# Two heads side by side in the row halves of the array, scores accumulated from key differences, exponentials over two banks

### What is the reference?

```python
# layer 0
qkv = einsum('oc,bcn->bon', w_qkv, x)                       # 8 heads of 64 channels each
attn = softmax(einsum('bhdn,bhdm->bhnm', q, k) * 64**-0.5)  # 1024 x 1024 for each head
out = einsum('bhnm,bhdm->bhdn', attn, v)
out = einsum('oc,bcn->bon', w_proj, out)
x = group_norm(out, 8 groups) * gamma + beta + x
# layer 1
h = group_norm(x, 8 groups) * norm_w + norm_b
q, k, v = split(einsum('oc,bcn->bon', qkv_w, h) + qkv_b)
h = attention(q, k, v)                                      # as above
x = x + einsum('oc,bcn->bon', proj_w, h) + proj_b
```

### What was edited?

The two heads of a pair are now worked on at the same time: head 0 lives in rows 0 to 63 of `q_hi`, `q_lo`, `k_hi`, `k_lo`, `k_step` and head 1 in rows 64 to 127, and head 1 runs four tiles behind head 0 (`LAG`). A step `S` takes one score tile of each head, in matmuls of 64 rows issued alternately for the two heads into two neighbouring banks. A score bank is no longer started anew for each tile: its first tile (`mt` 0 or 1) is made with `start` and the fourth pass `k_shift` x `q_shift`; each later tile adds the scores of `k_step`, the key block minus the key block two before it. The rest of the keys, `k_lo`, and `k_step` are made by three or four subtractions for each half (`split_keys`). The DMA copies of q and k between row halves are gone. The maxima are also made in matmuls of 64 rows, in most steps one of each head, and read by one reduction over two banks. Each exponential instruction covers two banks (both heads), and the ring of `p_f32` stays at eight tiles. The next pair's products now fill one `g_bank` in place of two, and the weighted values are added one tile at a time, seven steps behind the scores.

```diff
+LAG = 4
...
+TURN_STEPS = {(0, 0): 16, (0, 1): 26, (1, 0): 32, (1, 1): 42, (2, 0): 48, (2, 1): 55, (3, 0): 64}
+QK_STEPS = {2: 2, 0: 4, 3: 6, 1: 8}
+V_STEPS = {(1, 0): 12, (1, 1): 14, (2, 0): 28, (2, 1): 30, (3, 0): 44, (3, 1): 50}
...
+    def heads_at(S):
+        return [h for h in range(2) if 0 <= S - LAG * h < TILES]
+    def place(S, h):
+        return MT * h + (S - LAG * h) % MT
...
+    OPEN_GROUPS = [((i % 2, (0, 0, i)),) for i in range(MT)]
+    EARLY_GROUPS = [((0, (1, 0, i)), (1, (1, 0, i + 1))) for i in (0, 2)]
+    step_groups = {S: [] for S in range(STEPS)}
+    for S in range(2):
+        step_groups[S].append(((0, (1, 0, 4 + 2 * S)), (1, (1, 0, 5 + 2 * S))))
+    for S in range(2, 6):
+        step_groups[S].append(((0, (0, 1, 2 * S - 4)), (1, (0, 1, 2 * S - 3))))
+    for S in range(4, 6):
+        step_groups[S].append(((0, (1, 1, 2 * S - 8)), (1, (1, 1, 2 * S - 7))))
+    for S in range(6, 8 * 7 + 2):
+        group = []
+        if S < 8 * 7 - 2:
+            group.append((0, (0, 2 + (S - 6) // MT, (S - 6) % MT)))
+        group.append((1, (1, 1, S - 2)) if S < 10 else (1, (1, 2 + (S - 10) // MT, (S - 10) % MT)))
+        step_groups[S].append(tuple(group))
+    groups = []
     for L in range(LAYERS):
-        for part in range(2):
-            maxima += [("max", L, 0, 0, nt, mh) for nt, mh in OPEN_MAXIMA[part]]
-            maxima += [("shift", L, 0, 0, part)]
-        for p in range(PAIRS):
-            for q, h in ((p, 1), (p + 1, 0)):
-                if q < PAIRS:
-                    maxima += [("max", L, q, h, nt, mh) for mh in range(2) for nt in range(MT)] + [("shift", L, q, h, 0)]
...
+    SHIFT_AT = {2 + 4 * j: ((0, (j + 1) // 2) if j % 2 else (1, j // 2)) for j in range(UNITS - 1)}
+    SHIFTS = {(0, 0): 0, **{at: n + 1 for n, at in enumerate(SHIFT_AT.values())}}
+    DIVIDE_AT = {10 + 4 * u: u for u in range(UNITS - 2)}
+    DIVIDE_AT[66] = UNITS - 2
+    SUMS = {S: (2 * (S - 7), 2 * (S - 7) + 1) for S in range(7, 63)}
...
+    PRE, POST = {S: [] for S in range(STEPS)}, {S: [] for S in range(STEPS)}
+    EVICT = {S: [] for S in range(STEPS)}
+    EVICT_LATE = {S: [] for S in range(STEPS)}
+    def deal_item(it, size, S):
+        POST[S].append((it, 0, size // 2))
+        PRE[S + 1].append((it, size // 2, size))
+        EVICT_LATE[S + 1].append(it)
+    for p in range(PAIRS - 1):
+        for b, S in QK_STEPS.items():
+            deal_item(("qk", p + 1, b), 3 * CT, 2 * MT * p + S)
+    for (p, half), S in V_STEPS.items():
+        deal_item(("v", p, half), 4 * 3 * CT, S)
+    for (p, half), S in TURN_STEPS.items():
+        POST[S].append((("turn", p, half), 0, 1))
...
-        q_a = sb("q_a", [P, 2, 2, N], F16)
-        q_b = sb("q_b", [P, 2, 2, N], F16)
-        k_a = sb("k_a", [P, 2, 2, N], F16)
-        k_b = sb("k_b", [P, 2, 2, N], F16)
+        q_hi = sb("q_hi", [P, 2, N], F16)
+        q_lo = sb("q_lo", [P, 2, N], F16)
+        k_hi = sb("k_hi", [P, 2, N], F16)
+        k_lo = sb("k_lo", [P, 2, N], F16)
+        k_step = sb("k_step", [P, 2, N], F16)
+        k_f32 = sb("k_f32", [P, N], F32)
+        k_gap = sb("k_gap", [P, COLS], F32)
+        q_shift = sb("q_shift", [P, COLS], F16)
...
-        s_bank = [bank("s_bank0"), bank("s_bank1")]
-        o_bank = [bank("o_bank0"), bank("o_bank1")]
-        m_bank = [bank("m_bank0"), bank("m_bank1"), o_bank[1]]
...
+        s_bank = [two_banks("s_bank0"), two_banks("s_bank1")]
+        m_bank = two_banks("m_bank")
+        o_bank, g_bank = bank("o_bank"), bank("g_bank")
+        s_of = [[s_bank[a][:, h, :] for h in range(2)] for a in range(2)]
...
-            def copy_q(L, p, h):
-                sp.dma_start(q_a[own(1 - h), p % 2, h, :], q_a[own(h), p % 2, h, :]).then_inc(q_copied[h], 16)
...
-            def copy_k(L, p, h):
-                sp.dma_start(k_b[own(h), p % 2, h, :], k_a[own(h), p % 2, h, :]).then_inc(k_copied[h], 16)
...
+            def place_shift(L, at):
+                h = at[0]
+                sp.wait_ge(shift_read, L * UNITS + SHIFTS[at] + 1)
+                row = q_shift[h * HALF:h * HALF + 1, :].rearrange("o (a n) -> o a n", a=QT)
+                sp.dma_start(row, shift_rows[0:QT, h, :]).then_inc(shift_placed[h], 16)
...
-            def maximum(item):
-                what, L, p, h, *rest = item
-                n = MAX_INDEX[item]
-                if MAX_WAIT[n] is not None:
-                    pe.wait_ge(max_read, MAX_WAIT[n] + 1)
-                m = m_bank[MAX_BANK[n]]
-                if what == "shift":
-                    pe.wait_ge(rows_joined, SHIFTS[item] + 1)
-                    pe.transpose(m[:, 0:P], full_rows, ident).then_inc(max_made, 1)
-                else:
-                    nt, mh = rest
-                    pe.matmul(m[:, :], q_a[:, p % 2, h, nt * P:(nt + 1) * P], k_a[:, p % 2, h, half_cols(mh)],
-                              start=True, stop=True).then_inc(max_made, 1)
+            def maxima(L, group):
+                n = READ_INDEX[L, group]
+                if GROUP_WAIT[n] is not None:
+                    pe.wait_ge(max_read, GROUP_WAIT[n])
+                for b, (h, u, i) in group:
+                    p, nt, mh = u // 2, QT * (u % 2) + i % QT, i // QT
+                    if p and h == 0 and i % QT == 0 and (i == 0 or u % 2 == 0):
+                        pe.wait_ge(g_high, INDEX["qk", L, p, 1 if u % 2 else 3 if i else 0] + 1)
+                    last = pe.matmul(m_of[b], q_hi[own(h), p % 2, nt * P:(nt + 1) * P], k_hi[own(h), p % 2, half_cols(mh)],
+                                     start=True, stop=True)
+                last.then_inc(max_made, 1)
...
-            def scores(L, T):
-                p, h, nh, mt = T // SLOTS, (T % SLOTS) // (NH * MT), (T // MT) % NH, T % MT
-                st, s, G = p % 2, s_bank[T % 2], L * ATT + T
-                if T == 0:
-                    pe.wait_ge(open_low, (L + 1) * LOWS)
-                if T == 1:
+            def passes(L, S, h):
+                T = S - LAG * h
+                n, mt = T // MT, T % MT
+                st, rows, keys, cols = n // 2 % 2, own(h), slice(mt * P, (mt + 1) * P), half_cols(n % 2)
+                qh, ql = q_hi[rows, st, cols], q_lo[rows, st, cols]
+                first = mt < 2
+                high = (k_hi if first else k_step)[rows, st, keys]
+                three = [(high, qh, first), (high, ql, False), (k_lo[rows, st, keys], qh, False)]
+                return three + ([(k_shift[rows, :], q_shift[rows, :], False)] if first else [])
+            def scores(L, S):
+                if S == 0:
+                    pe.wait_ge(open_low, L + 1)
+                    pe.wait_ge(open_act, L * ACTS + OPEN_ACT[L]["whole", K1] + 1)
+                    pe.wait_ge(open_rest, L * RESTS + OPEN_REST["k0"] + 1)
+                if S == 1:
                     pe.wait_ge(open_act, (L + 1) * ACTS)
-                if G >= 2:
-                    pe.wait_ge(p_made, G - 1)
-                if T % (NH * MT) == 0:
-                    pe.wait_ge(shift_placed[h], 16 * (L * PAIRS + p + 1))
-                for g, t in ((0, 0), (1, 0 if p else QK_FIRST[0] - 1)):
-                    if T % SLOTS == t:
-                        pe.wait_ge(q_copied[g], 16 * (L * PAIRS + p + 1))
-                        pe.wait_ge(k_copied[g], 16 * (L * PAIRS + p + 1))
-                if T == MT:
-                    pe.wait_ge(late_shift_placed, 16 * (L + 1))
-                    pe.wait_ge(late_q_copied, 16 * (L + 1))
-                    pe.wait_ge(open_rest, L * RESTS + OPEN_REST[(Q1, 0)] + 1)
-                if T == NH * MT:
-                    pe.wait_ge(open_rest, (L + 1) * RESTS)
-                keys = slice(mt * P, (mt + 1) * P)
-                pe.matmul(s[:, :], k_a[:, st, h, keys], q_a[:, st, h, half_cols(nh)], start=True, stop=False)
-                pe.matmul(s[:, :], k_b[:, st, h, keys], q_b[:, st, h, half_cols(nh)], start=False, stop=True)\
-                    .then_inc(s_made, 1)
...
+                    pe.wait_ge(p_made, L * STEPS + S - 1)
...
+                        if k >= len(those):
+                            continue
...
+            def add_sum(L, z):
...
                         pe.wait_ge(open_rest, L * RESTS + OPEN_REST["v"] + 1)
                     if u % 4 == 0:
-                        pe.wait_ge(*free(("v", L, p, 1)))
-                c = q * (HALF + 1)
-                for mt in range(MT):
...
-            def exps(L, T):
-                u, j, G = T // MT, T // 2, L * ATT + T
-                U, s = L * UNITS + u, s_bank[T % 2]
-                act.wait_ge(s_made, G + 1)
-                if T % MT == 0 and U >= 2:
-                    act.wait_ge(o_made, U - 1)
-                if j >= RING:
-                    act.wait_ge(p_rest, L * POOL_RESTS + T - 2 * RING + 1)
-                act.activation(p_f32[:, j % RING, half_cols(T % 2)], s[:, :], ACT.Exp, scale=EXP_SCALE)
-                act.activation(p_hi[:, u % 2, T % MT, :], s[:, :], ACT.Exp, scale=EXP_SCALE).then_inc(p_made, 1)
```

(159 more changed lines are left out.)

540 lines of the change are left out of this document (212 added, 328 removed).

### Where does the old version spend its time?

The page is one execution under the profiler, slowest core; times in us unless marked ns, Lnnn a source line. Parts: engine busy times, 40 slices in busy tenths (PEclk is TensorE's granted clock), DMA queues, the critical chain, the costliest instruction groups (busy, mean ns, idle before and its releaser), DMA issues.

```text
span 483.7 us, 15032 instructions; the slowest of 8 cores (482.1 to 483.7 us)
## 1 busy us (share of the span) xinstructions
PE 460.8 (95%) x5387; PEld 288.5 (60%) x5387; DVE 324.5 (67%) x606; ACT 383.9 (79%) x720; POOL 327.5 (68%) x296
## 2 busy tenths in 40 slices
PE   7899999999999999999988899999999999999997
PEld 4454666567655666556564446765676566665564
DVE  3888685787569857825689876957674688573034
ACT  4967788899988998996648677988988889979830
POOL 7665678578966897994013655884788658979910
DMA  7910150010000400200000101200100002000004
GB/s 193 302 31 11 31 137 2 23 23 3 3 7 19 132 2 4 67 3 3 1 1 14 27 7 26 66 2 19 28 3 2 3 22 68 2 4 2 1 24 152
DMA packets 10999, 17.78 MB, mean 37 GB/s; under 512 B 1456, under 2 KB 6064, under 8 KB 10928
## 3 DMA queue, kind: packets, MB, share of 16 engines
q1 hardware_dynamic: 10928, 16.83, 12.9%
HBM read 10.50 MB, written 2.10 MB: 26 GB/s over the span
## 4 chain that ended last, share of the span: by engine, by line
PE 76%; ACT 9%; issue 6%; DVE 4%; DMA 2%; SPq 1%; POOL 1%; ACTq 0%; DVEq 0%; POOLq 0%
PE g_bank L662 18%; PE s_bank L739 11%; PE s_bank L740 10%; PE m_bank L678 7%; PE o_bank L758 5%; PE o_bank L759 5%; PE o_bank L760 5%; PE g_bank L693 3%; ACT p_f L1047 3%; ACT p_hi L1048 3%; PE o_bank L678 3%; PE s_bank L693 2%; DMA x_f<-x 2%; PE m_bank L693 2%; PE g_bank L713 1%
## 5 line engine op out<-in xcount | busy, mean ns | idle before, releaser
L571 POOL TENSOR_TENSOR p_lo<-p_f,p_hi 128x512 f16<-128x512 f32 x252 | 294.0, 1185 | 85.9 <-ACT p_hi L1048 84.5
L1047 ACT ACTIVATE p_f<-s_bank 128x512 f32<-128x512 f32 x256 | 154.4, 603 | 44.9 <-PE s_bank L740 41.1
L1048 ACT ACTIVATE p_hi<-s_bank 128x512 f16<-128x512 f32 x256 | 154.6, 604 | 0.0
L1173 DVE TENSOR_REDUCE maxes<-m_bank 128x1 f32<-128x512 f32 x182 | 121.5, 685 | 29.5 <-PE m_bank L678 28.2
L739 PE MATMUL s_bank<-q_a,k_a 128*128 128x512 f16 x256 | 97.0, 379 | 7.7 <-ACT p_hi L1048 3.1
L759 PE MATMUL o_bank<-v,p_hi 128*128 128x64 f16 x960 | 99.4, 193 | 0.5 <-issue 0.5
L758 PE MATMUL o_bank<-v,p_hi 128*128 128x65 f16 x960 | 99.4, 194 | 0.4 <-DVE o_pair L1194 0.4
L760 PE MATMUL o_bank<-v,p_lo 128*128 128x65 f16 x960 | 99.0, 193 | 0.0
L740 PE MATMUL s_bank<-q_b,k_b 128*128 128x512 f16 x256 | 96.8, 378 | 0.0
L758 PEld LDWEIGHTS o_bank<-v,p_hi 128*128 128x128 f16 x960 | 88.5, 97 | 8.7 <-issue 1.4
L759 PEld LDWEIGHTS o_bank<-v,p_hi 128*128 128x128 f16 x960 | 88.0, 99 | 8.1 <-issue 0.7
(11 more groups left out here) (245 smaller groups left out, 748.6 us busy)
## 6 DMA issues: line engine op xcount, KB each, us to landing
w_in<-w_qkv SPq DMA_DIRECT2D x5, 768.0 KB, 8.1
x_f<-x SPq DMA_DIRECT2D x8, 256.0 KB, 8.1
proj_in<-w_proj SPq DMA_DIRECT2D x4, 512.0 KB, 6.2
k_b<-k_a SPq DMA_DIRECT2D x16, 128.0 KB, 2.3
q_a<-q_a SPq DMA_DIRECT2D x14, 128.0 KB, 2.3
out<-y SPq DMA_DIRECT2D x7, 256.0 KB, 2.8
y<-w_qkv SPq DMA_DIRECT2D x2, 768.0 KB, 12.7
w_in<-w_qkv SPq DMA_DIRECT2D x4, 192.0 KB, 5.6
```

What stands on the lines that cost most here:

```text
L571: pool.tensor_tensor(p_lo[:, u % 2, mt, :], p_f32[:, T // 2 % RING, half_cols(T % 2)], p_hi[:, u % 2, mt, :], ALU.subtract).then_inc(p_res ...
L1047: act.activation(p_f32[:, j % RING, half_cols(T % 2)], s[:, :], ACT.Exp, scale=EXP_SCALE)
L1048: act.activation(p_hi[:, u % 2, T % MT, :], s[:, :], ACT.Exp, scale=EXP_SCALE).then_inc(p_made, 1)
L1173: dve.tensor_reduce(maxes[:, h, mh, nt:nt + 1], m[:, :], AX.X, ALU.max).then_inc(max_read, 1)
```

### What were the times without the change?

| what | value |
|---|---|
| time, median of 3 runs (lowest to highest) | 485.08 us (484.96 to 485.49) |
| the profiled execution's own time | 485.26 us |
| its span, slowest core | 483.7 us (other cores 482.1 to 483.5) |
| granted TensorE clock, all cores | 0.999 to 1.000 |
| busy: PE, PEld | 460.8 us (95%), 288.5 us (60%) |
| busy: ACT, POOL, DVE | 383.9 us (79%), 327.5 us (68%), 324.5 us (67%) |
| chain that ended last | PE 76%, ACT 9%, issue 6%, DVE 4%, DMA 2% |

### What happened to the run time?

Slower: a run takes 5.6% more time than it did.

The changed kernel takes 512.26 us (511.95 to 512.58 in 4 runs) against 485.02 us for the kernel before, 27.2 us more; the ratio is 1.056 (95% interval 1.054 to 1.058). The profiled execution took 511.95 us, its span is 510.4 us. All eight cores agree, 508.6 to 510.4 us. Their mean granted TensorE clock is 0.970 to 0.977, where it had been 0.999 to 1.000.

The account below looks back on a forecast made before the run. TensorE was taken to set attention's pace, ScalarE close behind. Saved TensorE work of 29 us, less 10 held back by ScalarE, less 2 for pairing and product bank, plus 3 from the openings, made 20 us: 465 us, range 449 to 485.

Parts of the forecast that it names:

- the two row halves work at the same time: Score and maxima matmuls in attention: matmuls in separate row groups overlap, so a layer's scores take 236 matmul times, not 256.
- The size of the saved work: TensorE in attention: fewer score and maxima matmuls save 68 matmul times, 14.6 us a layer, 29 us in all.
- Imperfect pairing and the single product bank cost a few us more: Attention: heads not always paired and one bank for the next pair's products, entered as a 2 us loss.
- ScalarE would hold back a third of the gain: Attention: ScalarE sheds only 3 to 5 us a layer, stays about 95% busy, and takes 10 us off the gain.
- the openings: The two stretches that q/k copies and half-height evictions leave: 2 to 3 us returned, entered as 3 us.
- The named way to slower: Attention: halves take turns, scores need 416 matmul times, maxima stay at 128; 69 us more, 554 us; slower given 0.15.

### Why was the prediction wrong?

The forecast was 465 us, a gain of 20 us, with 449 to 485 as the range; 512.26 us was measured, against 485.02 us before.

**The main cause.** The kernel now goes 298 times from matmuls over 64 rows to matmuls over 128 rows or back, and TensorE pauses 0.098 us at each change: 29.2 us, more than the 26.5 us by which its matmul work fell. Two smaller losses come on top. Matmuls that ran at the 1.2 GHz level in the first steps of each layer took 12.8 us more than they would at 2.4 GHz, and TensorE's other waits grew by 11.1 us. Together: 29.2 + 12.8 + 11.1 - 26.5 = 26.6 us, and the spans of the two profiled executions differ by 26.7. The pauses were shown by doing that part alone: the kernel before with its 256 maxima matmuls over 64 rows, in the same number and order, took 514.53 us against 485.85 us, with 378 changes of mode, 37.0 us of pauses and the granted clock at 1.00. And 224 further changes put into the changed kernel by matmuls of 16 columns brought it to 533.55 us, 21.3 us more; its trace has 22.0 us more of pauses, 4.3 us more lost at the low clock, 3.3 us of the added matmuls' own work and 7.1 us less of other waits. The Trainium skill, page "TensorEngine Tiling (Array Packing)", section "Key Properties", says: "Changing tiling mode (not just tile) drains the TensorE". The traces agree that TensorE pauses at each change, 0.098 us in each direction.

**That the two row halves work at the same time** was right. The two 64-row matmuls of a pair start within 0.01 us of each other and the next pair 0.21 to 0.23 us later, the distance at which one full-row matmul follows another. The Trainium skill, page "TensorE: Matmul & The Clock Gate", section "Measured speedup vs the span model", says in its table that four matmuls packed by rows ran 3.07 times as fast; this trace agrees that such matmuls overlap, with two of 64 rows in the time of one.

**The size of the saved work** was right: 29 us from 68 matmul times a layer, against 30.1 us less work in the score and maxima matmuls, and 26.5 us less in all matmuls together.

**The step that failed** is the term "Imperfect pairing and the single product bank cost a few us more", entered in the sum with 2 us. What it stands for came to 53 us: 29.2 us of mode changes, 12.8 us of clock and 11.1 us of waits. The mode change was missing altogether, though the diff showed it: each step issues scores and maxima over 64 rows and then sums, products and transposes over 128. In each layer the 44 steps in the middle hold two changes each, 88, and the first 16 and the last steps 43 more; the other 36 lie outside these stretches. No row of the kernel before could price a change, as it never changes mode. The clock was missing too, and the waits grew ahead of the maxima matmuls, which the forecast does not name (24.7 us), and not ahead of the products in their single bank, which it does (0.5 us).

**That ScalarE would hold back a third of the gain** was wrong. Its busy time fell by 37.0 us, from 383.9 to 346.9, where the forecast gave 3 to 5 us a layer, and it waited 75.3 us for scores. Its evictions of products fell from 64.0 to 47.3 us, and the second of two exponentials over two banks started 0.90 us after the first, not 0.95. The forecast read ScalarE's high share in the kernel before as the next limit, when what comes next is a chain of waits: TensorE's maxima matmuls need both banks read, VectorE takes 1.22 us for that where it took 0.685 us for one bank of three, and it also splits the keys. Of TensorE's 24.7 us of waits ahead of the maxima, 18.3 lie in the first 16 steps of the two layers, and 8.2 of them are two waits in which VectorE made the four subtractions of the key split before it read maxima that were ready. With that reduction cut to half the columns (0.69 us, and half of the keys left out) the kernel took 494.92 us, 17.3 us less, while the pauses at mode changes and the two long waits (3.38 and 3.74 us) stayed.

**The clock** was not foreseen. In the first steps head 1 has not begun, the weighted sums have not begun either (they come seven steps after the scores), and one pair of maxima follows another, each after a wait of about 1 us for VectorE. TensorE's work was thin there; in the first layer the granted clock fell to the 1.2 GHz level 34.8 us into the span, and again at 48.5 us, inside the wait of 3.93 us for VectorE. After the first fall the matmuls of 512 columns stood 0.43 us apart, which stretched the chain further. The timeline of the kernel after:

```profile
33.57 0.59 PE L641 MATMUL m_bank<-k_hi,q_hi 64*128 64x512 f16 x2 [1.05 <-DVE maxes L1155]
...
35.64 1.01 PE L641 MATMUL m_bank<-k_hi,q_hi 64*128 64x512 f16 x2 [0.88 <-DVE maxes L1155]
...
36.84 0.63 PE L628 MATMUL g_bank<-x_hi,w_hi 128*128 128x512 f16 x1
37.27 0.63 PE L628 MATMUL g_bank<-x_lo,w_hi 128*128 128x512 f16 x1
37.70 0.63 PE L628 MATMUL g_bank<-x_hi,w_lo 128*128 128x512 f16 x1
```

With unused matmuls in those gaps the clock stayed near full and the kernel took 504.54 us, 7.7 us less. The kernel before spent its first steps at full clock, with sums, products and full-row scores in them.

**That the openings would give back 2 to 3 us** was too much. They gave back less than 1 us: up to the first exponential the first layer took 30.7 us against 30.8, and from the last exponential of the first layer to the first of the second 50.1 us against 50.8.

**The named way to slower**, that the halves take turns and cost 69 us, did not happen. It was the only way past 485 us, the end of the range, that the forecast considered, and slower had been given a chance of 0.15.

What stays open: which of the waits ahead of the maxima could be taken away without more banks. Issuing the second half of a product ahead of the scores made it 517.06 us, 4.8 us more, so moving that half product is no remedy; reading the maxima ahead of the key split was not tried. Nor is it measured what the kernel would gain without the changes of row mode. Both runs that isolate them added changes; the one that took 124 away, by working on two steps at a time, took 582.12 us, because waits rose by 60 us. And how much the three parts shift into one another is open: the runs took them one at a time.

### What carries over to other kernels?

Row-half matmuls pay by the block, not by the matmul: count the changes between row modes that the order of the program makes, at 0.098 us each here, and set them against the saved columns (here the change saved 0.215 us a step on average, 68 matmul times in the 68 steps of a layer, and two changes a step cost 0.196 us). When TensorE gets faster, ask for each bank who must read it before it can be filled again and how long one such read takes; a reader at 64% busy can still set the pace when it has one buffer, or when its program puts other work ahead of the read. And a schedule in which one engine's work starts several steps late has thin first steps, where the clock can fall: 30.7 us at the 1.2 GHz level cost about 8 us here.

### What the hardware did that was not expected

- A change between matmuls over 64 rows and over 128 rows costs 0.098 us in either direction, for 512 columns as for 16. The weight load of the new mode starts at most 0.031 us ahead of its matmul, while between 512-column matmuls of one mode it starts as a rule 0.21 us ahead. At 281 of 298 changes the pause lies between 0.09 and 0.11 us, and it is never shorter than 0.096; where TensorE waits anyway it is partly hidden (37.0 us of pauses in the kernel before with half-row maxima made it 28.7 us slower).
- Two 64-row matmuls in different halves, into neighbouring banks, cost together what one costs: 0.215 us at 512 columns. Nothing was lost to the pairing itself.
- A VectorE subtraction of 256 columns with both inputs in SBUF took 0.42 us, and 1.38 us when it started 0.15 us after a GpSimd subtraction, as the timeline of the kernel after shows:

```profile
46.39 0.42 DVE L1108 TENSOR_TENSOR k_gap<-k_f 128x256 f32<-128x256 f32 x1
46.58 1.24 POOL L527 TENSOR_TENSOR p_lo<-p_f,p_hi 128x512 f16<-128x512 f32 x1 [9.33 <-ACT p_hi L1012]
46.73 1.38 DVE L1108 TENSOR_TENSOR k_step<-k_f 128x256 f16<-128x256 f32 x1
```

  It ended 0.29 us after GpSimd's did. The Trainium skill, page "SBUF — State Buffer", section "Summary: rules for kernel authors", says that when a VectorE instruction with two SBUF inputs meets a GpSimd one that reads SBUF, the one issued second waits until the first is done; `k_step`, issued 0.15 us behind GpSimd's, agrees. It lies in the 3.93 us wait described above, 0.96 us longer than the same shape alone; no run here priced it.
